# Three GpSimd tensor operations cut into pieces, with another merge order, in a four-batch audio tower

## What was changed

The gate product of 750 columns becomes three of 250; each of the two bias additions, over six token tiles, becomes three over two tiles. The semaphore is raised by the last piece. All turns of the merge are other ones; the lanes and their inner order stay.

```diff
 ORDER = merged("""
-m2 n m15 n m3 n m5 n8 m n m n9 m4 n4 m2 n m20 n m2 n2 m14 n4 m4 n m5 n10 m2 s14 t s6 t e3 s e s e s e s e2 s3 m
-v e s e v e t e t v e n v e n6 v e v e2 v e3 n e2 n2 v e2 v e2 n2 b n v2 e2 l n5 v n7 m n2 s13 v s m2 v t2 n m3
...
+m19 n5 m2 n m4 n6 m n6 m3 n6 m n m4 n m14 n2 m7 n2 m8 n m7 b m3 n m4 n m3 n9 s14 t s4 t e s e s e s e s e2 s e s
+e s3 v e s e v e t e v e v e t v e n5 e n e v n4 e5 v e n3 e v e2 n2 m v2 e2 l n7 m n4 v2 m2 v m n2 s14 n t m2
...
                     if what == "b0":
...
-                        nc.gpsimd.tensor_tensor(h0b[:, :, :], h0[r][:, :, :], tiles(R[:, R_BPROJ:R_BPROJ + D]), ALU.add
-                                                ).then_inc(h0b_ok.sem, 1)
+                        for n in range(0, NT, 2):
+                            ins = nc.gpsimd.tensor_tensor(h0b[:, n:n + 2, :], h0[r][:, n:n + 2, :],
+                                                          tiles(R[:, R_BPROJ:R_BPROJ + D])[:, n:n + 2, :], ALU.add)
+                        ins.then_inc(h0b_ok.sem, 1)
                     elif what == "g":
                         n = key[2]
                         pool.wait_ge(*emptied_at(b, ("M", "zg", n)))
-                        nc.gpsimd.tensor_tensor(gT[r][:, n, 0:T], gT[r][:, n, 0:T], sg[r][:, n % 2, :], ALU.mult
-                                                ).then_inc(gated.of(b), 1)
+                        for a in range(0, T, T // 3):
+                            ins = nc.gpsimd.tensor_tensor(gT[r][:, n, a:a + T // 3], gT[r][:, n, a:a + T // 3],
+                                                          sg[r][:, n % 2, a:a + T // 3], ALU.mult)
+                        ins.then_inc(gated.of(b), 1)
...
                     elif what == "bo":
                         pool.wait_ge(*normed[2].at(b, NPAIR))
-                        nc.gpsimd.tensor_tensor(h1[u][:, :, :], h1[u][:, :, :], tiles(R[:, R_BP:R_BP + D]), ALU.add
-                                                ).then_inc(h1b_ok.sem, 1)
+                        for n in range(0, NT, 2):
+                            ins = nc.gpsimd.tensor_tensor(h1[u][:, n:n + 2, :], h1[u][:, n:n + 2, :],
+                                                          tiles(R[:, R_BP:R_BP + D])[:, n:n + 2, :], ALU.add)
+                        ins.then_inc(h1b_ok.sem, 1)
```

More of the change, by code:

```diff
@@ L226 @@
 ORDER = merged("""
-m2 n m15 n m3 n m5 n8 m n m n9 m4 n4 m2 n m20 n m2 n2 m14 n4 m4 n m5 n10 m2 s14 t s6 t e3 s e s e s e s e2 s3 m
-v e s e v e t e t v e n v e n6 v e v e2 v e3 n e2 n2 v e2 v e2 n2 b n v2 e2 l n5 v n7 m n2 s13 v s m2 v t2 n m3
-n2 m4 s3 m e3 s e2 n e s2 e v e n s e s e s2 v e2 m s v e s2 v e s m v2 t2 m n2 v m2 n2 m3 v2 e2 v f2 e v f e2
-f2 v f5 e3 v e s2 m2 f m f m s e f m s3 f2 m s f b f5 m2 f m3 f2 s f5 s f2 m2 f2 m s2 f2 s3 v n v s2 e s5 m t s3
-e s m4 t m3 e t2 m v s2 e v e m3 t s m v e2 v m e4 m3 e m4 v e2 s v e s m f t f e f2 m v2 f2 e2 m2 v m3 l v m e
@@ new lines @@
+e s3 v e s e v e t e v e v e v t e v n5 e n e v n4 e5 v e n3 e v e2 n2 m v2 e2 l n7 m n4 v2 m2 v m n2 s14 n t m2
+t n3 m n2 m s3 e s2 e s e s2 e s e s3 e m v e2 s e s e m v e t e m t m3 v e v e m3 v e2 n e v m n e n v e n e m3
+v2 e s2 v f2 e s2 v f3 v2 f e f2 e s v e2 f b m s m f3 m s2 m s f4 s f s m2 f2 s2 f5 m2 f m s f6 m2 f2 s5 f2 s2
+m2 f s t s3 f v s e m4 v e t m2 v m2 t e s4 v e2 m2 v e2 m3 e3 m3 v e2 m3 s v e m e v t2 f e t m2 f3 v e l m2 v2
+e m12 v e s v s4 m v e2 s2 v e v e s3 v2 e2 v t s2 v e s2 v e s m v e t v e t2 s2 v2 s e2 s3 v2 e s v e s2 v e
@@ new lines @@
+s2 v2 e2 s e v s e s m e2 m e v e2 v e2 o m v e t e t o v2 e2 o2 v2 e2 m2 e v o2 v s3 v s e v f2 e s m s e v s2
+v b s2 m f2 n f3 n f2 e f n2 v e s e f s f s2 f7 v e2 f2 n f3 e n6 v f3 n t2 v f n f e2 f4 v n3 v e3 v n5 e5 n v
+e s e n v n2 e s f2 s2 n s n f3 e n2 f3 s n3 s n s n v e s v t2 s3 e n s5 l s n7 v2 t2 n e s v s e s n2 v n s2 e
+v e n s n v e v e s2 n3 v2 e2 v n s v e v n2 e n t s v e n s n s3 v t n2 t2 e v e n v n8 e v2 e v e v e v e n2 v
+e4 v n e n e v e2 v e2 v n4 e2 o2 v2 e2 s2 o s2 o s3 v2 n2 s2 o s2 v n s v s2 n o s3 t2 v s3 v2 s e s2 f e3 v e
@@ L242 @@
+s f2 b e3 s3 v e s e v f t2 e2 v f e v e v e v e2 v f e5 v e f2 e v e2 v e v e f3 l f8 s2 f4 s5 f2 s7 f v2 t2 f8
+e3 v s2 e2 s e s2 e2 f2 v e s e v s f e2 s2 v t s e s f2 v t e s5 v2 t2 e f v s2 v2 t2 f e v2 f3 v2 f3 e v f e v
+e v e v e v e f5 v2 e v e v e f v e v e v e f6 v2 e v e v e v e f6 v f8 v s6 f2 t s5 t s4 f v e s e t s v e s f
+v e v e o v e f4 t v e v e o t v2 e v e v e t v e v e v o e v2 e v e v e v e v2 o v o8
 """)
```

## The computation

```python
# M: gated convolution
xe = x @ W_in.T;  h = silu(conv4(xe) + conv_b)
y  = (silu(h @ W_x.T) * silu(h @ W_z.T)) @ W_out.T      # the gate product, 384 features
h0 = gamma * (y - mean) / (std + 1e-6) + beta
# A: 12 heads, causal
h1 = h0 + softmax_causal(q @ k.T / 4) @ v @ w_proj.T + b_proj
# F: three experts, top-2 gate, causal
out = h1 + combined(h1) @ Wp + bp
```

## The kernel as it stood

| | before |
|---|---|
| time, median of 3 (lowest to highest) | 719.18 us (715.15 to 719.43) |
| profiled execution, its own time | 716.11 us |
| its span | 712.9 us |
| TensorE busy | 654.7 us (92%), 4152 matmuls |
| VectorE busy | 489.9 us (69%), 1047 instructions |
| ScalarE busy | 308.0 us (43%) |
| GpSimd busy | 180.8 us (25%), 295 instructions |
| chain that ended last | TensorE 63%, VectorE 21%, ScalarE 7%, GpSimd 4%, issue 4% |
| granted TensorE clock | 0.964 of full speed |
| convolution tap on VectorE (L1155), 36 of them | 38.2 us, mean 1061 ns |

### Profiler output for the unedited kernel

How to read it: one execution, slowest core, us unless ns; L and a number is a source line. 1 busy time by engine, 2 the same in 40 slices (tenths; PEclk the granted TensorE clock), 3 DMA queues, 4 the chain that set the end, 5 groups by cost and what they waited for, 6 DMA issues and landing times.

```text
span 712.9 us, 11051 instructions
## 1 busy us (share of the span) xinstructions
PE 654.7 (92%) x4152; PEld 394.0 (55%) x4152; DVE 489.9 (69%) x1047; ACT 308.0 (43%) x443; POOL 180.8 (25%) x295
## 2 busy tenths in 40 slices
PE   7799797998999999999999999999999869997897
PEld 4357474443555556466564555765564434664675
DVE  2796559748889678888467875894684495833752
ACT  3332220472447443732746752235526745356242
POOL 3025121160015414512223122431202502431110
PEclk9999897899899999999999999999999989999799
DMA  7300084107233000280230000205710200000002
GB/s 217 81 0 1 10 203 113 34 3 194 69 86 77 1 0 4 57 198 10 67 98 2 2 1 0 68 1 132 195 35 3 65 2 2 2 3 0 2 2 65
DMA packets 30587, 37.52 MB, mean 53 GB/s; under 512 B 5223, under 2 KB 30003, under 8 KB 30408
## 3 DMA queue, kind: packets, MB, share of 16 engines
q1 hardware_dynamic: 29989, 36.46, 20.1%
q10 hardware_dynamic: 547, 0.37, 0.2%
HBM read 20.48 MB, written 16.34 MB: 52 GB/s over the span
## 4 chain that ended last, share of the span: by engine, by line
PE 63%; DVE 21%; ACT 7%; POOL 4%; issue 4%; DMA 1%; ACTq 0%; DVEq 0%; POOLq 0%
PE acc L771 13%; PE ps L682 10%; PE ps L758 5%; PE ps L702 5%; PE ps L738 5%; PE ps L715 4%; DVE m L1236 4%; PE ps L706 3%; PE ps L719 3%; DVE m L1232 3%; PE ps L730 2%; PE ps L755 2%; PE ps L779 2%; PE ps L756 2%; DVE cv L1155 2%
## 5 line engine op out<-in xcount | busy, mean ns | idle before, releaser
L1430 POOL TENSOR_SCALAR_AFFINE_SELECT pt<-pt 125x500 f32<-125x500 f32 (+1 forms) x144 | 75.6, 528 | 360.6 <-ACT pt L973 277.0
L973 ACT ACTIVATE pt<-ps 125x750 f32<-125x750 f32 (+4 forms) x168 | 105.0, 656 | 114.9 <-PE ps L756 67.8
L738 PE MATMUL ps<-ks,qs 96*128 96x500 bf16 (+3 forms) x384 | 90.0, 324 | 11.7 <-DVE m L1236 6.6
L682 PE MATMUL ps<-cv,W 128*128 128x375 f32 x288 | 94.5, 484 | 1.0 <-DVE gT L1167 0.7
L1232 DVE TENSOR_REDUCE m<-ps 125x1 f32<-125x625 f32 (+1 forms) x96 | 79.2, 865 | 16.6 <-PE ps L740 15.7
L758 PE MATMUL ps<-qs,ks 98*128 98x250 bf16 (+3 forms) x384 | 76.2, 308 | 6.8 <-DVE m L1236 2.1
L1236 DVE TENSOR_REDUCE m<-ps 125x4 f32<-125x500 f32 (+2 forms) x72 | 70.4, 1019 | 13.7 <-PE ps L740 13.6
L682 PEld LDWEIGHTS ps<-cv,W 128*128 128x128 f32 x288 | 54.0, 191 | 38.0 <-issue 2.6
L977 ACT ACTIVATE pt<-ps 125x1000 f32<-125x1000 f32 (+1 forms) x72 | 59.7, 864 | 31.0 <-PE ps L758 30.5
L771 PE MATMUL acc<-pt,vaug 125*32 125x250 f32 (+3 forms) x960 | 67.1, 394 | 3.2 <-POOL pt L1430 3.0
L771 PE MATMUL acc<-pt,v 125*65 125x250 f32 (+3 forms) x240 | 65.6, 388 | 2.9 <-POOL pt L1430 2.8
(11 more groups left out here) (191 smaller groups left out, 1080.6 us busy)
## 6 DMA issues: line engine op xcount, KB each, us to landing
stackd<-parts SPq DMA_DIRECT2D x16, 281.2 KB, 3.7
qs<-stackd SPq DMA_DIRECT2D x8, 562.5 KB, 5.0
ks<-stackd SPq DMA_DIRECT2D x8, 562.5 KB, 6.4
stackd<-parts SPq DMA_DIRECT2D x8, 421.9 KB, 3.5
stackd<-parts SPq DMA_DIRECT2D x16, 140.6 KB, 3.5
qs<-stackd SPq DMA_DIRECT2D x8, 281.2 KB, 3.6
ks<-stackd SPq DMA_DIRECT2D x8, 281.2 KB, 4.9
xin<-x_dram SPq DMA_DIRECT2D x3, 504.0 KB
```

The source lines that it names most:

```text
L682: mm = nc.tensor.matmul(d[0:m, C1 + s:C1 + s + HALF], w[k], src[k][:, s:s + HALF], start=(k == 0), stop=(k == n - 1))
L738: nc.tensor.matmul(d[0:WL, c + s:c + e], qs[0:STACK, SLOT[g], h + k, P * i:P * i + WL], ks[0:STACK, SLOT[g], h + k, s:e], start=True, stop ...
L973: ins = nc.scalar.activation(pt[:, i % 2, h, a0:T], ring(b, key)[0:P, c:c + T - a0], ACT.Exp, scale=HD ** -0.5 if st == "F" else DH ** -0.5)
L1430: nc.gpsimd.affine_select(out=diag, in_=diag, compare_op=ALU.is_ge, fill=0.0, base=0, pattern=[[0, diag.shape[1]], [1, P]], channel_multip ...
```

## Timing with the edit

Change in run time: -1.3%.

The changed kernel takes 707.99 us, median of 4 runs (706.72 to 708.98), against 719.04 us before (median of 4, 715.15 to 719.43). The ratio is 0.9867, 95% interval 0.9841 to 0.9893: faster by 1.3%. The profiled execution took 708.98 us, its span is 707.0 us, 5.9 us less than before; the execution profiled before was one of the quicker ones (716.11 us), so the two traces show only about half of the 11 us between the medians.

The account below looks back on a forecast made before the run. The prediction took TensorE to bound the kernel, busy for 654.7 of 712.9 us. It summed 719 + 2.5 (pieces) - 2 (VectorE let in) - 5 (better order) to 714.5 us, range 703 to 727.

Parts of the forecast that it names:

- The splitting is about neutral: GpSimd's gate products and bias additions cut in pieces: 2.5 us of exposed cost against 2 us given back by VectorE.
- The tap that it named: VectorE tap beside the gate product from 40.6 us: 2.33 us, mean 1.06; shorter pieces may let VectorE in between, 2 us.
- The pieces cost 11 us of GpSimd and 2.5 us of time: Two more instructions cost 0.55 us for each of 20 GpSimd operations, 11 us in all; 2.5 us likely exposed.
- A better order takes a tenth of TensorE's idle, 5 us: Second batch's mixer moved earlier into the first's: TensorE, idle for 58 us, gets back perhaps a tenth, 5 us.
- The refitted merge decides: With the splitting about neutral, the new order of steps across the kernel settles the outcome, by 5 us.

## Review

### Why the prediction gave half of the gain

**The main cause.** The kernel became faster because the new order gives TensorE work of the second batch while VectorE finishes the norm of the first. Before, TensorE stood still for 4.19 us at 72 to 76 us, waiting for VectorE to write the last normed rows, and then ran at a granted clock of 0.50 and 0.64 in the two stretches of 4 us behind. The new order up to the first attention scores alone, with whole GpSimd operations, took 708.69 us, ratio 0.9890 (0.9859 to 0.9922), which is 7.9 us by the ratio. With only four steps of the second batch's mixer moved in the old order, among them the gate projection put ahead of the transposes that wait, a kernel took 707.72 us, ratio 0.9883 (0.9849 to 0.9916); its first score started 7.06 us earlier and its last result was copied 7.62 us earlier, so the gain was kept to the end. Up to the first score TensorE was idle for 4.4 us less than before in both kernels, and busy for 2.6 us less (four steps moved) and 1.5 us less (new order up to the scores) with the same matmuls. The four moves were tried together; that the gate projection has the larger part is read from landmarks (5.25 of 7.06 us), not from a run of its own.

That the whole change, ratio 0.9867 (0.9841 to 0.9893), stands no better than these two kernels fits two other parts of it that nearly cancel: the new turns behind the first scores cost 3.9 us (alone, with whole operations, 720.86 us, ratio 1.0054), and the pieces win 3.8 us back.

On the clock, the Trainium skill, "TensorE: Matmul & The Clock Gate", section "What's actually happening", says that the array's default state is the throttled one and that activity lifts it. The traces agree in part: the clock was 0.50 behind the opening of 4.19 us and 1.00 behind one of 1.51 us, but with the new order up to the first scores it was 0.50 from 76 to 80 us behind one of 1.82 us. So a shorter opening did not keep the clock up each time, and the steady part of the gain is the idle time.

**"The splitting is about neutral", 2.5 us of cost against 2 us of gain: the step that failed.** With the new order the pieces took 3.8 us off: run on one chip, the whole new merge took 711.74 us (709.84 to 720.31) with whole operations and 707.96 us (706.57 to 709.67) with pieces. The sum had put the pieces at 0.5 us of loss; this is 4.3 of the some 5 us by which the forecast of 4.5 us fell short of the measured 9.6 us (by the ratio). With the old order the same pieces cost 0.24%, about 1.7 us (718.38 us, ratio 1.0024, 1.0001 to 1.0047). The prediction priced both terms at meetings of GpSimd and VectorE in the trace of the old order, and the meeting that paid is one that the new order makes. The tap that it named, 2.33 us beside a gate product, was cut with the old order to at most 1.84 us, to no gain. In the new order, with whole operations, a multiplication on VectorE that takes 0.93 us alone took 3.26 us, because it began while GpSimd was adding a bias for 2.61 us, and TensorE waited 2.27 us for it; with pieces it took 1.64 us and the wait was 0.65 us. It belongs to the turns behind the first scores: with these turns alone, whole operations and the old opening, the trace has the same 3.26 and 2.27 us, and with the new opening alone no such multiplication takes more than 1.36 us. This meeting is worth about 1.6 us; where the rest of the 3.8 us between the medians comes from stays open.

The Trainium skill, "SBUF — State Buffer", section "Who interferes with whom", says that a VectorE instruction with two SBUF inputs contends with a GpSimd instruction that reads SBUF, and that this contention is an exclusive lock. The trace agrees: the multiplication has two such inputs and ended 0.81 us behind the addition, nearly its time alone, and cutting the addition cut the wait.

**"The pieces cost 11 us of GpSimd and 2.5 us of time": too much per piece.** With the same order on both sides GpSimd's busy time rose by 7.5 us (old order, 180.8 to 188.3) and by 6.4 us (new, 179.4 to 185.8). A gate product that meets nothing takes 1.79 us in three pieces and 1.52 us whole, so two more instructions cost 0.27 us and not 0.55; the fixed cost was read off instructions over 192 columns of another shape.

**"A better order takes a tenth of TensorE's idle, 5 us": near in size, by luck.** The whole new merge with whole GpSimd operations took 711.56 us against 717.03 us and, on another chip, 711.74 us against 716.68 us: 5.5 and 4.9 us by the medians, 4.5 and 3.0 us by the ratios (0.9938 and 0.9958). But that is the 7.9 us won up to the first scores less what the turns behind them lose, and the prediction saw neither. Nor is it all idle time: in the first of these two traces TensorE's idle falls by 3.1 us (58.2 to 55.1) and its busy time by 2.5 us (654.7 to 652.2), at a mean clock of 0.970 where it was 0.964. The opening at 72 us shows what was left out: besides its 4.19 us of idle it cost some 3.0 us of clock (3.10 us busy at 0.50 and 4.00 us at 0.64 in the 8 us that follow). It stood in the trace before, but the sum was taken from idle time as a whole and not from its places.

**"The refitted merge decides": true of the sign only.** Without the new order the pieces gain nothing; but of the gain of the full change, 8.3 to 9.6 us by two measurements of its ratio (0.9884 and 0.9867), the merge alone gives about half.

### What to carry to other kernels

Before estimating what another order brings, list the places where the bottleneck engine stands still, name what it waits for there, and look at the granted clock of the stretch behind each: here one opening of 4.19 us cost some 3 us more in clock. Four steps of independent work put in the right places were worth as much as a whole new order with pieces. And price a second change in the schedule in which it will run: cutting long GpSimd instructions cost 1.7 us with the old order and won 3.8 us with the new one, where a piece ends sooner beside a VectorE instruction that TensorE waits for.

### What was not expected of the hardware

A VectorE multiplication of 0.93 us was stretched to 3.26 us by a GpSimd addition of 2.61 us that had begun 0.16 us earlier, and to 1.64 us by the first of three pieces. Two more instructions on GpSimd cost 0.27 us in all for a gate product (1.79 against 1.52 us), half of the 0.55 us that a fixed cost read off smaller instructions of another shape gave. The granted clock behind the same opening of 3.14 us was 0.57 in one execution and 1.00 in another of the same steps.
